# Attention scores of two heads as one pair on two row halves of TensorE in float32r, with TensorE's order regrouped

## The edit

- q and k are split into two float32r parts instead of three bf16 parts (three products instead of six: 48 rows and two shift rows). The second part is written by VectorE, so the two GpSimd instructions of `split` for each third are gone.
- Two heads lie on rows 0 to 49 and 64 to 113. One quarter is now one half of the queries for two heads: two matmuls of 404 columns on two row halves, into two banks of the same PSUM buffer. The exponential still has 808 columns.
- TensorE walks in pairs of quarters: both score quarters of the pair, then (in the first pair of a unit) both halves of the weighted sums, then the dense pieces of both quarters. ScalarE does both exponentials of a pair first, and then what belonged to the two quarters.
- The transfers of parts and shift are rearranged; loads of a group are as many as before, those of the shift two instead of one.

```diff
-KB = 6
+KB = 3
-Q_PARTS = (0, 0, 1, 1, 0, 2)
-K_PARTS = (0, 1, 0, 1, 2, 0)
+ROWS = 64
+Q_PARTS = (0, 1, 0)
+K_PARTS = (0, 0, 1)
...
-        Qs = sb("Qs", [KS, 2, 4, NP], BF16)
-        Ks = sb("Ks", [KS, 2, 4, NP], BF16)
+        Qs = sb("Qs", [128, 2, 2, NP], F32R)
+        Ks = sb("Ks", [128, 2, 2, NP], F32R)
...
-                for hf in range(2):
-                    last = mm(ps_s[0:rows(tile), n % 2, hf, 0:HF],
-                              Ks[:, (half + g) % 2, j, TS * tile:TS * tile + rows(tile)],
-                              Qs[:, (half + g) % 2, j, hf * HF:hf * HF + HF], start=True, stop=True)
+                hf, p = divmod(j, 2)
+                for r in range(2):
+                    last = mm(ps_s[0:rows(tile), n % 2, r, 0:HF],
+                              Ks[ROWS * r:ROWS * r + KS, (half + g) % 2, p, TS * tile:TS * tile + rows(tile)],
+                              Qs[ROWS * r:ROWS * r + KS, (half + g) % 2, p, hf * HF:hf * HF + HF],
+                              start=True, stop=True)
                 last.then_inc(sem["s_filled"], 1)
...
-                if hf == 0:
-                    pe.wait_ge(sem["exp_done"], upto("exp_done", b, 4 * unit + 4))
+                pe.wait_ge(sem["exp_done"], upto("exp_done", b, 4 * unit + 2 * hf + 2))
...
             def step(i, prep, att, fin, parity):
-                for q in range(4 * UNITS):
-                    unit, j = divmod(q, 4)
-                    if att and unit + 1 < UNITS:
-                        scores(i, unit + 1, j, parity)
...
-                    if att and j in (1, 2):
-                        weigh(i, unit, parity, j - 1)
-                    if q in FILLS:
...
+                for pair in range(2 * UNITS):
+                    unit, first = divmod(pair, 2)
...
+                    for j in (2 * first, 2 * first + 1):
+                        if att and unit + 1 < UNITS:
+                            scores(i, unit + 1, j, parity)
+                        if prep and unit + 1 == UNITS:
+                            scores(i + 1, 0, j, 1 - parity)
+                    if att and first == 0:
+                        for hf in range(2):
+                            weigh(i, unit, parity, hf)
+                    for q in (2 * pair, 2 * pair + 1):
+                        if q in FILLS:
...
-                nc.scalar.activation(probs[0:m, (half + unit) % 2, j].rearrange("p (a n) -> p a n", a=2),
+                hf, p = divmod(j, 2)
+                nc.scalar.activation(probs[0:m, (half + unit) % 2, 2 * p:2 * p + 2, hf * HF:hf * HF + HF],
                                      ps_s[0:m, n % 2, :, 0:HF], ACT.Exp).then_inc(sem["exp_done"], 1)
```

More of the change, by code:

```diff
@@ L28 @@
 F32 = mybir.dt.float32
-BF16 = mybir.dt.bfloat16
+F32R = mybir.dt.float32r
 C, IMG, P, S, D = 3, 224, 16, 8, 192
@@ L67 @@
     flag_seen=3, ln1_pool=2, xn_ready=1,
-    hi_ready=6, r_ready=6, mid_ready=3, parts_ready=3, parts_written_0=16, parts_written_1=16, parts_written_2=16,
+    hi_ready=6, lo_ready=6, parts_written_0=16, parts_written_1=16, parts_written_2=16,
     group_loaded_0=192, group_loaded_1=192, group_loaded_2=192, m_loaded=384, shift_written=16,
-    shift_loaded_0=16, shift_loaded_1=16, shift_loaded_2=16, s_filled=84, exp_done=84, pv_done=42,
+    shift_loaded_0=32, shift_loaded_1=32, shift_loaded_2=32, s_filled=84, exp_done=84, pv_done=42,
     o_copied=6, o_bcast=6, o_guess=6, o_chain=7, o_ready=3,
@@ L134, in early_fusion @@
         f = sb("f", [128, 2, NP])
-        r = sb("r", [128, 2, NP])
-        parts = sb("parts", [128, 2, 3, NP], BF16)
-        Qs = sb("Qs", [KS, 2, 4, NP], BF16)
-        Ks = sb("Ks", [KS, 2, 4, NP], BF16)
+        parts = sb("parts", [128, 2, 2, NP], F32R)
+        Qs = sb("Qs", [128, 2, 2, NP], F32R)
+        Ks = sb("Ks", [128, 2, 2, NP], F32R)
         v = sb("v", [TL, 2, NT, NH, HD + 1])
@@ L148, in early_fusion @@
         neg = sb("neg", [NH, NP])
-        shift = sb("shift", [NH, 2, NP], BF16)
+        shift = sb("shift", [NH, 2, NP], F32R)
+        no_shift = sb("no_shift", [NH, 2, NP])
         probs = sb("probs", [TL, 2, 4, NP])
@@ L266, in write_parts @@
                         sp.wait_ge(sem["group_loaded_2"], upto("group_loaded_2", a, 0))
-                    sp.wait_ge(sem["parts_ready"], upto("parts_ready", a, c + 1))
-                    sp.dma_start(scr_parts[128 * c:128 * c + 128], parts[:, (half + c) % 2])\
+                    sp.wait_ge(sem["lo_ready"], upto("lo_ready", a, 2 * c + 2))
+                    sp.dma_start(scr_parts[128 * c:128 * c + 128], parts[:, (half + c) % 2].bitcast(F32))\
                         .then_inc(sem[f"parts_written_{c}"], 16)
@@ L273, in load_group @@
                 for first, dst, which in ((0, Qs, Q_PARTS), (D, Ks, K_PARTS)):
[L274 to L277, removed]
+                    src = scr_parts[first:first + D].rearrange("(g p r d) s n -> d g p r s n", p=2, r=2, d=HD)
+                    for r in range(2):
+                        for b, part in enumerate(which):
+                            sp.dma_start(dst[ROWS * r + HD * b:ROWS * r + HD * b + HD, half].bitcast(F32), src[:, g, :, r, part])\
+                                .then_inc(sem[signal], 16)
             def load_shift(g, half):
-                sp.dma_start(Qs[KR:KS, half], scr_shift[:, 4 * g:4 * g + 4])\
-                    .then_inc(sem[f"shift_loaded_{g}"], 16)
+                src = scr_shift.rearrange("s (g p r) n -> s g p r n", p=2, r=2)
+                for r in range(2):
+                    sp.dma_start(Qs[ROWS * r + KR:ROWS * r + KS, half].bitcast(F32), src[:, g, :, r])\
+                        .then_inc(sem[f"shift_loaded_{g}"], 16)
             def load_for_maxima(a, half):
@@ L295, in send_shift @@
                 sp.wait_ge(sem["shift_ready"], upto("shift_ready", a, 1))
-                sp.dma_start(scr_shift.rearrange("s h n -> h s n"), shift[:]).then_inc(sem["shift_written"], 16)
+                sp.dma_start(scr_shift.rearrange("s h n -> h s n"), shift[:].bitcast(F32)).then_inc(sem["shift_written"], 16)
                 sp.wait_ge(sem["shift_written"], upto("shift_written", a, 16))
@@ L347, in step @@
                         sp.sem_inc(sem["m_loaded"], PER["m_loaded"])
-                        sp.dma_start(scr_shift, t["no_shift"]).then_inc(sem["shift_written"], 16)
-                        sp.dma_start(Qs[KR:KS, 1 - parity], t["no_shift"][:, 0:4]).then_inc(sem["shift_loaded_0"], 16)
+                        sp.dma_start(scr_shift.rearrange("s h n -> h s n"), no_shift[:])\
+                            .then_inc(sem["shift_written"], 16)
+                        for r in range(2):
+                            sp.dma_start(Qs[ROWS * r + KR:ROWS * r + KS, 1 - parity].bitcast(F32), no_shift[0:2])\
+                                .then_inc(sem["shift_loaded_0"], 16)
                 if fin:
@@ L481, in scores @@
                     pe.wait_ge(sem[f"group_loaded_{g}"], upto(f"group_loaded_{g}", b, 192))
-                    pe.wait_ge(sem[f"shift_loaded_{g}"], upto(f"shift_loaded_{g}", b, 16))
-                for hf in range(2):
-                    last = mm(ps_s[0:rows(tile), n % 2, hf, 0:HF],
-                              Ks[:, (half + g) % 2, j, TS * tile:TS * tile + rows(tile)],
-                              Qs[:, (half + g) % 2, j, hf * HF:hf * HF + HF], start=True, stop=True)
+                    pe.wait_ge(sem[f"shift_loaded_{g}"], upto(f"shift_loaded_{g}", b, 32))
+                hf, p = divmod(j, 2)
+                for r in range(2):
+                    last = mm(ps_s[0:rows(tile), n % 2, r, 0:HF],
+                              Ks[ROWS * r:ROWS * r + KS, (half + g) % 2, p, TS * tile:TS * tile + rows(tile)],
+                              Qs[ROWS * r:ROWS * r + KS, (half + g) % 2, p, hf * HF:hf * HF + HF],
+                              start=True, stop=True)
                 last.then_inc(sem["s_filled"], 1)
@@ L492, in weigh @@
                 m = rows(tile)
-                if hf == 0:
-                    pe.wait_ge(sem["exp_done"], upto("exp_done", b, 4 * unit + 4))
-                    if unit == 0:
-                        pe.wait_ge(sem["a_drained"], upto("a_drained", b, a_nth["v", 3]))
+                pe.wait_ge(sem["exp_done"], upto("exp_done", b, 4 * unit + 2 * hf + 2))
+                if hf == 0 and unit == 0:
+                    pe.wait_ge(sem["a_drained"], upto("a_drained", b, a_nth["v", 3]))
                 if tile == 0:
@@ L509, in maxima @@
                     g, j = divmod(head, 4)
+                    p, r = divmod(j, 2)
                     if j == 0 and g:
@@ L520, in maxima @@
                             lo = hf * (HF - 1)
-                            last = mm(ps_s[0:TL, n % 2, hf, 0:HF], Qs[0:KR, at, j, TS * tile:TS * tile + TL],
-                                      Ks[0:KR, at, j, lo:lo + HF], start=True, stop=True)
+                            last = mm(ps_s[0:TL, n % 2, hf, 0:HF],
```

(65 more changed lines are left out.)

## The program it belongs to

```python
h = concat([tok(x), txt], axis=1)                      # [32, 807, 192]
qkv = layernorm(h) @ qkv_w.T + qkv_b                   # 12 heads of 16
attn = softmax(einsum('bhnd,bhmd->bhnm', q, k) * 16 ** -0.5)
h = h + einsum('bhnm,bhmd->bhnd', attn, v) @ proj_w.T + proj_b
h = h + soft_moe(layernorm(h))                         # 8 experts with 4 slots each
```

## Where the time went without the edit

| what | value |
|---|---|
| median of 3 runs | 4133.57 us (4121.15 to 4134.81) |
| span of the profiled execution, which has no other time of its own | 4141.0 us |
| PE (TensorE matmul) busy | 3957.9 us, 96% |
| PEld (weight load) busy | 2144.0 us, 52% |
| ACT (ScalarE) busy | 2512.1 us, 61% |
| DVE (VectorE) busy | 1871.2 us, 45% |
| POOL (GpSimd) busy | 494.8 us, 12% |
| mean granted TensorE clock | 0.948 |

### Its profile

How to read it: one execution, slowest core, us unless ns; L and a number is a source line. 1 busy time by engine, 2 the same in 40 slices (tenths; PEclk the granted TensorE clock), 3 DMA queues, 4 the chain that set the end, 5 groups by cost and what they waited for, 6 DMA issues and landing times.

```text
span 4141.0 us, 78186 instructions
## 1 busy us (share of the span) xinstructions
PE 3957.9 (96%) x25984; PEld 2144.0 (52%) x25984; DVE 1871.2 (45%) x5500; ACT 2512.1 (61%) x3297; POOL 494.8 (12%) x357
## 2 busy tenths in 40 slices
PE   5999999999999999999999999999999999999996
PEld 3455555555554555555555545555545555545543
DVE  3354444444444444445444444544444444444433
ACT  0666666665666665666656566656566655666672
POOL 1111011111011110111110111110111101111100
PEclk6999999999999999999999999999999999999996
DMA  3322323232323232322223232323232223232220
GB/s 81 63 65 59 63 58 67 56 70 54 68 51 74 56 70 54 69 50 68 62 55 63 54 70 56 73 52 67 52 73 56 67 57 67 52 72 58 50 44 13
DMA packets 153753, 249.45 MB, mean 60 GB/s; under 512 B 24891, under 2 KB 127593, under 8 KB 153205
## 3 DMA queue, kind: packets, MB, share of 16 engines
q1 hardware_dynamic: 153204, 242.51, 27.9%
HBM read 163.01 MB, written 80.65 MB: 59 GB/s over the span
## 4 chain that ended last, share of the span: by engine, by line
PE 94%; issue 2%; ACT 2%; DVE 1%; SPq 0%; DMA 0%; POOL 0%; POOLq 0%; DVEq 0%; ACTq 0%
PE ps_o L500 27%; PE ps_s L484 27%; PE ps_a L380 8%; PE ps_a L399 7%; PE ps_c L425 4%; PE ps_a L383 4%; PE ps_a L413 3%; PE ps_c L438 2%; PE ps_c L471 2%; PE ps_c L458 2%; PE ps_c L432 2%; PE ps_a L392 1%; ACT probs L574 1%; PE ps_c L448 1%; PE ps_c L442 1%
## 5 line engine op out<-in xcount | busy, mean ns | idle before, releaser
L574 ACT ACTIVATE probs<-ps_s 115x808 f32<-115x808 f32 (+1 forms) x2688 | 2202.2, 842 | 1303.8 <-PE ps_s L484 1300.6
L484 PE MATMUL ps_s<-Qs,Ks 98*115 98x404 bf16 (+1 forms) x5376 | 1400.9, 356 | 93.5 <-issue 74.3
L500 PE MATMUL ps_o<-probs,v 115*17 115x404 f32 (+1 forms) x10752 | 1231.2, 528 | 0.9 <-ACT probs L574 0.9
L484 PEld LDWEIGHTS ps_s<-Qs,Ks 98*115 98x115 bf16 (+1 forms) x5376 | 606.5, 135 | 900.6 <-issue 551.5
L500 PEld LDWEIGHTS ps_o<-probs,v 115*17 115x17 f32 (+1 forms) x10752 | 181.4, 96 | 433.2 <-issue 413.2
L380 PE MATMUL ps_a<-w_conv_sb,xa_sb 128*108 128x192 f32 (+1 forms) x1792 | 360.4, 347 | 26.8 <-DVE h L697 18.4
L380 PEld LDWEIGHTS ps_a<-w_conv_sb,xa_sb 128*108 128x108 f32 (+1 forms) x1792 | 305.0, 181 | 104.0 <-DVE h L697 62.3
L399 PE MATMUL ps_a<-xnT,w_qk_sb 96*128 96x404 f32 x768 | 314.0, 532 | 4.5 <-ACT f L591 3.5
L1035 POOL TENSOR_TENSOR parts<-r,const 128x808 bf16<-128x808 f32 x96 | 168.6, 1756 | 1180.2 <-DVE r L715 1180.2
L711 DVE CAST parts<-f 128x404 bf16<-128x404 f32 x192 | 99.6, 519 | 428.8 <-ACT f L591 428.8
L1024 POOL TENSOR_TENSOR ve<-mv,const 117x7 f32<-117x7 f32 x32 | 6.7, 208 | 2104.2 <-DVE mv L767 2104.2
(11 more groups left out here) (119 smaller groups left out, 3405.4 us busy)
## 6 DMA issues: line engine op xcount, KB each, us to landing
scr_parts<-parts SPq DMA_DIRECT2D x96, 606.0 KB, 3.0
Qs<-scr_parts SPq DMA_DIRECT2D x576, 101.0 KB, 3.8
Ks<-scr_parts SPq DMA_DIRECT2D x576, 101.0 KB, 4.9
xa_sb<-in_x SPq DMA_DIRECT2D x32, 756.0 KB, 4.8
out<-y SPq DMA_DIRECT2D x32, 486.0 KB
xb_sb<-in_x SPq DMA_DIRECT2D x64, 189.0 KB, 5.1
out<-y SPq DMA_DIRECT2D x32, 60.8 KB
scr_shift<-in_no_shift SPq DMA_DIRECT2D x32, 37.9 KB, 2.2
```

Of the source, the lines that this page charges most:

```text
L484: last = mm(ps_s[0:rows(tile), n % 2, hf, 0:HF], Ks[:, (half + g) % 2, j, TS * tile:TS * tile + rows(tile)], Qs[:, (half + g) % 2, j, hf * ...
L500: last = mm(ps_o[32 * j:32 * j + HD + 1, hf, 0:HF], v[0:m, half, tile, 4 * g + j], probs[0:m, (half + unit) % 2, j, hf * HF:hf * HF + HF], ...
L574: nc.scalar.activation(probs[0:m, (half + unit) % 2, j].rearrange("p (a n) -> p a n", a=2), ps_s[0:m, n % 2, :, 0:HF], ACT.Exp).then_inc(s ...
```

## Forecast, written ahead of the run

The prediction took TensorE as the bound, with 94% of the chain. About 540 us saved on scores, less about 420 us of new waits and some tens for shared banks, netted about 100 us: 4030 us, range 3840 to 4250.

## Timing with the edit

Run time went up by 7.1%.

| what | before | after |
|---|---|---|
| median of four runs each | 4134.19 us (4121.15 to 4142.29) | 4420.73 us (4410.85 to 4431.48) |
| span of the profiled execution (its own time after: 4431.48 us) | 4141.0 us | 4429.7 us |
| PE busy | 3957.9 us, 96% | 3964.6 us, 90% |
| mean granted TensorE clock | 0.948 | 0.884 |

The change is slower by 7.1% (ratio 1.0711, 95% interval 1.0653 to 1.0769), about 287 us. The page of the kernel after answers to the earlier trace rows: the busy times, the clock in 40 slices, the chain by engine and by line, and three groups.

A forecast was written before the change was run, and what follows sets the result against it.

The forecast's parts named there:

- Two float32r matmuls run side by side, in one pass at the bf16 rate: In the scores on TensorE: a pair's two matmuls overlap on their row halves, so a quarter costs about 0.2 us.
- The rival that the prediction priced at 4270 us: In the scores: float32r streams no faster than a float32 pass, 0.40 us for 404 columns; about 4270 us in all.
- A quarter costs 0.2 us, which saves 540 us: In the scores: about 0.42 us a quarter falls by 0.2 us, over 2688 quarters, nearly all on the chain.
- The regrouping gives about 420 us back by new waits: At second pairs, scores wait for two exponentials, about 1.7 us, little covered: 13 us per image, about 420 us over 32.
- The net gain is about 100 us: Whole kernel: score saving of about 540 us less about 420 us of waits and some tens for shared banks.

## Afterwards

### Why the prediction was wrong

The prediction was 4030 us, 3840 to 4250 us, and faster. The measured median is 4421 us, against 4134 us before.

**The main cause is a lower granted TensorE clock, which the new score matmuls bring.** The clock fell from 0.948 to 0.884. The clock not granted (span times one less the clock) rose from 215 us to 514 us, by 299 us, which is about the whole loss of 287 us. The waits do not make up that number: counted only while PE is busy, in windows of 1 us, it rose from 178 to 464 us, by 286 us. At an even clock the change would have been a draw: span times clock is 3926 us before and 3916 us after. What the low level costs stands in the trace: 16 sums take 1.48 us at a clock of 1.00 and 2.82 us at 0.51.

Kernels between the two show that the new scores are needed for this, and that the new order (quarters walked in pairs) does not do it by itself. With the old scores in the new order the clock was 0.957 (4287 us); with the new scores in that order it was 0.888 in bf16 (4350 us) and 0.884 in float32r (4421 us). In the old order, with hardly any waits for exponentials, the new scores also had 0.888 in bf16 (4213 us).

Step by step:

- *Two float32r matmuls run side by side, in one pass at the bf16 rate: right.* A second pair behind a first adds about 0.17 us (0.55 us for four matmuls, 0.39 us for two), for 404 columns in two heads. The Trainium skill ("TensorE: Matmul & The Clock Gate", "The mechanism" of its Part 3) says that matmuls on different row groups overlap; this trace agrees, with that 0.17 us. The rival that the prediction priced at 4270 us, float32r streaming no faster than a float32 pass (0.40 us), did not happen.
- *A quarter costs 0.2 us, which saves 540 us: about twice what came.* It costs 0.28 us within a pair of quarters and 0.37 to 0.39 us alone, no less than the 0.35 us of before: the prediction took the pass of 0.17 us for nearly the whole. The scores' line is busy for 409 us less (1401 to 992 us), but a part of that had lain under other matmuls. PE's work at the full clock (busy time less the clock not granted in it, an estimate) fell from 3780 to 3500 us, by 280 us; 54 us of that come with the new order alone (3726 us with the old scores).
- *The regrouping gives about 420 us back by new waits: right in kind, too large.* The regrouping alone, with the old scores, cost 4.0% (4287 us), PE's idle time rising from 183 to 402 us; with the change it is 465 us, 282 us more than before. The waits of scores for exponentials went from 15 to 200 us, and the rest is spread over copies and smaller waits.
- *The net gain is about 100 us: the step that failed.* The sum had no term for the clock. It took durations from a profile with a mean clock of 0.948 and put them into a kernel that is granted 0.884. That term is 286 us (299 us with the waits counted in). Gain and waits were both sized too large, and the two misses largely cancel: 280 us won and 282 us lost instead of 540 and 420. That this part of the sum came out near is luck.

The shares depend on the order in which the parts are taken. With float32r the new order is the better one (4421 against 4733 us), with bf16 pairs the old one (4213 against 4350 us). In the old order float32r instead of bf16 costs the pairs 520 us, the clock falling from 0.888 to 0.807; in the new order it costs 71 us, at nearly the same clock. Splitting the two halves of the sums in the changed kernel cut PE's idle time from 465 to 315 us and made it slower all the same (4541 us, clock 0.832).

What makes the clock fall is shown in part. In the trace of the changed kernel, taken in steps of 1 us, the clock falls from its full level 123 times, and at 80 of these falls PE had been idle for 1 us or more in the six steps up to it. (Six steps are a choice of this count.) Of all such stretches at the full clock 21% have that much idle time, so here most falls come behind waits. Waits are not enough: with the old scores in the new order PE is idle for 402 us, and while it is busy only 150 us of clock are not granted, against 464 us with the change. Nor are they needed: with one head at a time in float32r, PE was busy for 98% of the span and was granted 0.617, the kernel took 6313 us, only 2 of 30 falls came behind such idle time, and a stretch of 40 us without a gap had 0.50. The Trainium skill ("TensorE: Matmul & The Clock Gate", "HAM oscillation — how this bites in real kernels") tells of the clock as something that gaps in TensorE's work bring down; most falls of the changed kernel agree, the kernel with one head at a time does not, and there the measurement decides.

Which part of the new scores counts stays open. The pairing on two row halves is not it by itself: in float32r the same heads of 50 rows, unpaired, had 0.617, and paired 0.795 to 0.815. One head of 50 rows in bf16 and one of 98 rows in float32r were not run, so fewer rows for each matmul remain a rival to the row halves. Why the new order keeps more of the clock in float32r (0.884 against 0.807) is open too. My own theory, that a pair costs the clock because it streams for half as long, is not borne out: issuing every pair twice gave 0.818 to 0.848 against 0.795 to 0.815 (5108 us), a little more and far from 0.948. In bf16 it was not tried.

### What to carry to other kernels

A sum of durations from a profile holds only as long as the granted clock stays what it was, so a change to the kind of matmul (type, rows, concurrent tiles) needs a term for the clock, and the mean granted clock is the first number to read in the new profile. Try such a change one part at a time: here the pairs in bf16 cost 1.9% in the order of before, and float32r on top of them 12.3% more (1.1438 / 1.0186). When two buffers are filled back to back and released by a slower engine, put work behind the second fill, or the wait comes back as idle time (183 to 402 us from the order alone).

### What the runs showed of the hardware

- A busy PE row does not tell the clock. In the kernel with one head at a time in float32r, 40 us with 40.00 us of PE busy ran at 0.50, and 35 us with 35.00 us busy, in the stretch with the patch convolution and the projection, at 1.00.
- At the full clock a second pair of matmuls of 50 rows and 404 columns on two row halves adds 0.16 to 0.17 us behind a first in float32r (0.55 less 0.39 us) and 0.17 us in bf16 (0.48 less 0.31 us). A lone pair takes 0.37 to 0.39 us in float32r and 0.31 us in bf16.
- The type can cost the clock: with the pairs in the order of before it was 0.888 in bf16 and 0.807 in float32r (4213 and 4733 us); with the type only the bytes of the parts' transfers changed. One head at a time, in float32r and on 50 rows, took 1.53 times the kernel before, although its span times clock was 3894 us against 3926 us.
- The score weight loads took 187 ns on average in float32r and 134 ns in bf16, for the same 50 rows and 115 columns, and 135 ns in bf16 for 98 rows.
